# Engine loops of the local attention layers and of the first cross attention, written out with constants

**Trace summary.** How to read it: one execution, slowest core, us unless ns; L and a number is a source line. 1 busy time by engine, 2 the same in 40 slices (tenths; PEclk the granted TensorE clock), 3 DMA queues, 4 the chain that set the end, 5 groups by cost and what they waited for, 6 DMA issues and landing times.

```text
span 4134.0 us, 61789 instructions
## 1 busy us (share of the span) xinstructions
PE 3360.2 (81%) x20027; PEld 2141.6 (52%) x20027; DVE 2214.0 (54%) x5410; ACT 2119.7 (51%) x4353; POOL 623.3 (15%) x414
## 2 busy tenths in 40 slices
PE   6999999998766687787887887878858888278887
PEld 4666666665434365464564664655633333146665
DVE  3666656663333564664655646647536665743332
ACT  4545545553444465565664564655734666143333
POOL 1010100000000431332423314314211110000000
PEclk8999999999877888898898898889978999587778
DMA  1000000000001000000000000000002110000000
GB/s 58 12 6 8 12 6 12 8 4 16 28 8 34 1 15 8 7 16 12 1 16 12 1 16 12 3 19 9 1 18 33 26 28 5 5 26 2 2 0 26
DMA packets 41556, 55.04 MB, mean 13 GB/s; under 512 B 6653, under 2 KB 35081, under 8 KB 40425
## 3 DMA queue, kind: packets, MB, share of 16 engines
q1 hardware_dynamic: 41032, 51.64, 4.8%
q10 hardware_dynamic: 288, 0.46, 0.1%
HBM read 41.41 MB, written 0.52 MB: 10 GB/s over the span
## 4 chain that ended last, share of the span: by engine, by line
PE 37%; DVE 12%; ACT 10%; issue 8%; POOL 1%; ACTq 0%; SPq 0%; DVEq 0%; DMA 0%; POOLq 0%
PE psum L1991 3%; PE psum L283 3%; PE psum L1292 3%; PE psum L263 2%; ACT shared L2434 2%; PE psum L2033 2%; PE psum L2069 2%; PE psum L2057 2%; ACT shared L2420 2%; DVE shared L2238 2%; PE psum L2012 2%; PE psum L1240 2%; PE psum L2047 2%; PE psum L2071 1%; PE psum L2000 1%
## 5 line engine op out<-in xcount | busy, mean ns | idle before, releaser
L2434 ACT ACTIVATE shared<-shared 128x128 f32<-128x128 f32 (+1 forms) x768 | 383.2, 502 | 123.8 <-DVE shared L2273 122.8
L2268 DVE CUSTOM_DVE_ANT_0 shared<-psum,const 128x128 f32<-128x128 f32 (+1 forms) x768 | 204.0, 303 | 362.5 <-PE psum L2049 355.5
L1919 POOL TENSOR_TENSOR shared<-shared 128x1024 f32<-128x1024 f32 x96 | 225.8, 2352 | 1075.4 <-DVE shared L2238 707.1
L2443 ACT ACTIVATE shared<-psum 128x384 f32<-128x384 f32 x384 | 186.7, 486 | 290.2 <-PE psum L2057 290.2
L853 ACT ACTIVATE shared<-psum 128x512 f32<-128x512 f32 (+1 forms) x256 | 140.3, 548 | 365.4 <-PE psum L663 365.4
L750 DVE CUSTOM_DVE_ANT_0 shared<-psum,shared 128x1024 f32<-128x1024 f32 (+1 forms) x256 | 243.3, 988 | 149.8 <-PE psum L643 149.8
L1389 DVE TENSOR_REDUCE shared<-psum 128x1 f32<-128x1024 f32 (+1 forms) x256 | 243.5, 986 | 104.7 <-PE psum L1240 101.1
L1482 ACT ACTIVATE shared<-psum 128x512 f32<-128x512 f32 (+1 forms) x448 | 228.9, 570 | 93.1 <-PE psum L1251 92.7
L1991 PE MATMUL psum<-shared 128*128 128x512 f32 x384 | 233.0, 739 | 43.7 <-DVE shared L2238 37.5
L643 PE MATMUL psum<-shared 64*128 64x512 f32 (+1 forms) x1024 | 252.0, 532 | 18.7 <-DVE shared L742 16.2
L663 PE MATMUL psum<-ident,shared 128*128 128x128 f32 (+1 forms) x1664 | 243.5, 282 | 8.6 <-DVE shared L765 7.7
(11 more groups left out here) (326 smaller groups left out, 7243.8 us busy)
## 6 DMA issues: line engine op xcount, KB each, us to landing
shared<-in_lqkv SPq DMA_DIRECT2D x6, 1536.0 KB, 6.5
shared<-shared SPq DMA_DIRECT2D x366, 25.0 KB
shared<-in_w SPq DMA_DIRECT2D x32, 193.0 KB, 2.4
shared<-in_mask_i SPq DMA_DIRECT2D x4, 800.5 KB, 4.0
shared<-in_ctx SPq DMA_DIRECT2D x4, 768.0 KB
shared<-in_lwo SPq DMA_DIRECT2D x6, 512.0 KB, 3.9
shared<-in_w1e SPq DMA_DIRECT2D x18, 129.0 KB, 2.1
shared<-in_w2e SPq DMA_DIRECT2D x18, 128.0 KB, 2.1
```

What stands on the lines that cost most here:

```text
L1919: pool.tensor_tensor(k.qk_tok[:, x], k.rot1[:, x], k.rot2[:, x], ALU.add).then_inc(k.l_added, 1)
L2434: out = act.activation(k.l_probs[:, h % 4, o:o + w], k.l_masked[:, h % 4, c:c + w], ACT.Exp, bias=k.l_nmax[:, h % 4, t:t + 1], scale=k.l_r ...
```

**Timings so far.**

| what | value |
| --- | --- |
| median of 3 runs | 4116.4 us (4106.52 to 4118.19) |
| the profiled execution's own time | 4135.82 us |
| its span | 4134.0 us, 61789 instructions |
| TensorE matmuls busy | 3360.2 us, 81% |
| TensorE weight loads busy | 2141.6 us, 52% |
| VectorE busy | 2214.0 us, 54% |
| ScalarE busy | 2119.7 us, 51% |
| GpSimd busy | 623.3 us, 15% |
| chain of waits that ended last | PE 37%, VectorE 12%, ScalarE 10%, issue 8% |
| first cross attention | about 80 to 970 us of the span |
| local layers | about 1340 to 3060 us of the span |

**Reference program.**

```python
x = x + _L0_xattn_ref(_layernorm(x, axis=-1), ctx_1024, ctx_1024, mask_BxSxS2_bk1, ...)
...
x = x + _L1_ffn_ref(_layernorm(x, axis=-1), ...)
...
def _L0_xattn_ref(query, key, value, mask, Wq, Wk, Wv, bq, bk, bv, Wo, bo):
    ...                                     # q, k, v per head of 64
    scores = jnp.einsum('nhkd,nhjd->nhkj', q, k) / jnp.sqrt(jnp.float32(D))
    scores = jnp.where(mask[:, None, :, :], NEG, scores)
    attn = jax.nn.softmax(scores, axis=-1)
    y = jnp.einsum('nhkj,nhjd->nhkd', attn, v)
    ...
    return concat @ Wo + bo

def _L1_ffn_ref(...):
    def attn_layer(x, Wqkv, qs, ksc, Wo):
        ...                                 # 16 heads of 64
        q = l2norm(q) * qs
        k = l2norm(k) * ksc
        ...                                 # rotary tables
        out = local_attention(q, k, v)      # window of 32
        ...
        return out @ Wo
    for i in range(DEPTH):                  # DEPTH = 6
        x = attn_layer(shift_tokens(x), Wqkv[i], q_scale[i], k_scale[i], Wo[i]) + x
        x = ffn_layer(shift_tokens(x), ln_g[i], ln_b[i], W1[i], b1[i], W2[i], b2[i]) + x
    return x
```

**Modification.** Loops of the engines' programs become loops of the Python that writes the program: over sequences and head pairs in the first cross attention, on all five engines, and over the layers in the local layers. Every value waited for there is now a constant. The increments that followed those waits are dropped. Loops of the other blocks stay.

```diff
 def l0_slots(e, slot):
...
     def middle(n):
-        with e.Fori(0, L0_PAIRS // 2 - 1) as m:
+        for m in range(0, L0_PAIRS // 2 - 1):
             for j in range(2, 6):
                 slot(j, n * L0_PAIRS + m * 2, n, m * 2)
 
-    with e.Fori(0, NB - 1) as n:
+    for n in range(0, NB - 1):
         middle(n)
...
 def l0x_sync(sp, k):
...
-    with sp.Fori(0, NB) as n:
+    for n in range(0, NB):
         sp.wait_ge(k.a_fill, 2 * n + FREE)
-        sp.sem_inc(k.sync_turn, 1)
...
-        with sp.Fori(0, L0_PAIRS // 2) as pp:
+        for pp in range(0, L0_PAIRS // 2):
...
 def l0x_gpsimd(pool, k):
...
-    with pool.Fori(0, NB) as n:
+    for n in range(0, NB):
...
             dve.wait_ge(k.a_scores, 4 * s + 2 * half + a + 1)
-            dve.sem_inc(k.vector_turn, 1)
             dve.tensor_tensor_reduce(k.a_p[:, t, a, c0:c0 + w],
...
 def l1f_sync(sp, k):
     sp.wait_ge(k.res, RES["l1f"])
-    with sp.Fori(0, DEPTH) as i:
+    for i in range(0, DEPTH):
         sp.wait_ge(k.l_tab, i + FREE)
-        sp.sem_inc(k.sync_turn, 1)
...
     layer(0, [0])
-    with pool.Fori(0, DEPTH - 1) as i:
+    for i in range(0, DEPTH - 1):
         layer(i, range(1, NB + 1))
...
     layer(0, True, False)
-    with pe.Fori(0, DEPTH - 1) as i:
+    for i in range(0, DEPTH - 1):
         layer(i, False, False)
     layer(DEPTH - 1, False, True)
...
             dve.wait_ge(k.l_exp, H - 3 + FREE)
-            dve.sem_inc(k.vector_turn, 1)
             for c, w, t in ((0, K0, 0), (K0, K1, 1)):
...
-    with dve.Fori(0, DEPTH - 1) as i:
+    for i in range(0, DEPTH - 1):
         layer(i, False, False)
...
-    with act.Fori(0, DEPTH - 1) as i:
+    for i in range(0, DEPTH - 1):
         layer(i, False, False)
```

More of the change, by code:

```diff
@@ L575, in l0x_gpsimd @@
     pool.wait_ge(k.ctxT_ready, NG * NB + FREE)
-    with pool.Fori(0, NB) as n:
+    for n in range(0, NB):
         pool.wait_ge(k.a_v_psum, NG * L0_PAIRS * n + FREE)
-        pool.sem_inc(k.pool_turn, 1)
         pool.tensor_copy(k.a_ctx[:], k.ctxT[:, bass.ds(n * C, C)]).then_inc(k.a_ctx_ready, 1)
```

**Estimate beforehand.** It took TensorE as the cross attention's limit, back edges and clock as the local layers' loss. 42 us, about 4, 38, some 6 and 5 make 95 us, giving 4020 us, between 3980 and 4070.

**Effect.** The edit saved 1.6% of the run time.

The changed kernel takes 4050.14 us as the median of 4 runs (4047.87 to 4052.86), against 4116.43 us (4106.52 to 4118.19) before: ratio 0.9844, 95% interval 0.9827 to 0.9862. Its profiled execution has a span of 4046.1 us and its own time is 4047.87 us. The profiled execution of before took 4135.82 us, 19 us above its median, so differences between the two traces (87.9 us of span) come out larger than the 66 us that the timed runs show.

A forecast was written before the change was run, and what follows sets the result against it.

The forecast's parts named there:

- The local layers, forecast from their sixth layer: Six local layers: the already written-out sixth shows what the five looped ones become; first stretch 102.40 us against 112.81.
- three stretches: Local layer, from the previous layer's end to its three sequences' projections, the third to the feed-forward's output: 112.81, 58.18, 61.15 us looped.
- The pattern itself: Sixth local layer, written out with constants before the change: stretches of 102.40, 54.67 and 55.76 us for the same instructions.
- 42 us for four back edges: Local layers' loop: each of four back edges costs 10.4 us, through TensorE standing still 4.85 us and slow matmuls after.
- with the back edges alone: Whole kernel: 45 us would be left if the part owed to the clock came out differently.
- The increments and the tails, 6 us: Local layers: the layers' tails and the semaphore increments dropped on VectorE give some 6 us.
- The cross attention, 5 us: First cross attention, nearly 900 us: TensorE busy 97.89 of 100 us at full clock, so writing out gives 5 us.
- A slower kernel, given 0.03: Whole kernel: the chance, 0.03, that the change makes it slower.
- The sum, 95 us: Whole kernel: gains of back edges, first iteration, later stretches, tails and increments, and cross attention together, 95 us.
- third stretch: Local layers, third sequence up to the feed-forward's output: gains 3 to 5 us through the clock, five times.

**Why the prediction was right in the way and missed in the sizes.**

**Main cause.** The 66 us come for the most part from dropping, in the local attention layers, the register instructions that worked out the waited values on the engines that hand TensorE its operands, together with VectorE's increments. With the loops gone, but VectorE, ScalarE and GpSimd again working out their waited values from a register and VectorE's increments back, the kernel took 4096.4 us, ratio 0.996 to before; with registers on all four engines 4096.3 us, ratio 0.9951; with constants everywhere 4050.1 us, ratio 0.9844. So 1.16 of the 1.56 per cent hang on those register instructions and increments, and laying the bodies out straight, with the cross attention written out too, gives 0.49 per cent with the registers kept. VectorE (with its increments) alone gives back 0.73 points, ScalarE alone 0.58, TensorE alone 0.49, the increments alone 0.17: the parts are spread, and they do not add up. How much of each is delay and how much clock was not separated. Of the 48.3 us by which the local layers got longer with registers on the three engines, 25.0 us are idle time of TensorE and 23.4 us its busy time for the same matmuls.

**The local layers, forecast from their sixth layer: right in size.** The prediction took what constants give from the sixth layer, which was already written out before: 212.83 us for its three stretches against 232.14 us in a loop iteration. In the changed kernel a loop layer's three stretches took 212.57 us in the trace. The first layer gained 10.9 us between the traces, where some 11.5 us follow from the prediction's terms, and the next four 71.8 us, where some 72 us do. The stage as a whole gave 76.0 us, where about 90 us were forecast: the sixth layer lost 6.7 us, and the 6 us booked for increments and tails do not show beside the rest.

**The pattern itself moved.** The prediction took the sixth layer as fixed. In the changed kernel's trace its three stretches took 219.04 us, 6.2 us more, though its waits had constants before as well. Its clocks there were 0.93, 0.91 and 0.83, where they had been 0.92, 1.00 and 0.94. The same code got the slow clock at other places when other work had run before it, so part of the pattern's lead was luck of the clock.

**The step that failed: what the pattern's lead is made of, with 42 us for four back edges and 45 us left "with the back edges alone".** The prediction held the two forms of a layer to be the same instructions and named two causes for the difference, the back edge and the clock behind it. The same are only the instructions that count as busy: a loop iteration also ran 157 register instructions on VectorE, 172 on ScalarE and 178 on TensorE, the sixth layer at most 3. They were the main cause, together with VectorE's increments, and the sum has no term for them. It booked the whole difference of a layer's first stretch, 10.4 us, to the back edge. In the trace of before 5.0 us of that are TensorE's busy time, at a clock of 0.86 against 0.92, and of the 5.4 us of idle time the stall is 4.16 us (4.85 against 0.69 us). All four stalls hold 16.3 us. With no back edge in the local layers but registers kept, the kernel was 17 us below before (4096.3 against 4113.6 us), with about 6 us of the cross attention in it. With the loop kept and its closing branch hinted, the stall was gone (0.77 us), but the clock still fell to 0.50 just behind it, and the kernel took 4111.2 us, ratio 0.9999. The stall is real, 4.85 us cut to 0.69 with straight code and to 0.77 with the hint, but it is the smaller part of what writing out brought here.

**The increments and the tails, 6 us: not separated from the clock's play.** With VectorE's increments alone put back the kernel took 4061.3 us, 11 us more, at overlapping intervals of the ratios (0.9843 to 0.988 against 0.9827 to 0.9862).

**The cross attention, 5 us: right.** With that stage's loops put back, the local layers behind it began 5.7 us later in the trace. That kernel took 15 us more in all, but 13.3 us of its trace lie in the unchanged code of the local layers, at a clock of 0.89 instead of 0.91.

**A slower kernel, given 0.03, did not come about.** In the cross attention's straight code TensorE is busy 98.56 of 100 us, at a clock of 1.00, against 97.89 us with the loops.

**The sum, 95 us, against 66 us measured.** The traces differ by 87.9 us of span, near the sum. The trace of before was of an execution of 4135.82 us, 19 us above the kernel's median, with a mean clock of 0.886; thirty later runs of that kernel had 0.885 to 0.894 and none took more than 4124.97 us. So terms taken from that trace as differences of stretches were likely too large for the median kernel; how much each was, no run shows. Two smaller points: the sixth layer's lead in its third stretch is 5.4 us in the trace (61.15 against 55.76 us), where the sum used 3 to 5, and the 45 us left with the back edges alone do not follow from its terms (42 and the cross attention's 5 make 47). The range, 3980 to 4070 us, held the time because the sixth layer shows the effect of constants whatever its cause; by the causes that the prediction named, that was luck.

**What to carry to other kernels.**

In this kernel, where engines hand each other small pieces, waited values worked out from a loop's register cost more than the loop's jumps: with VectorE's increments 1.16 points of the ratio, where the four pauses hold 16.3 us, 0.4 per cent of the time. In another of the kind, count the register instructions in the body, which a table of busy instructions leaves out, and undo them on one group of engines at a time before crediting the back edge. A stretch that stands in the trace in both forms forecast well how long the changed stretch takes, but not why, and its clock changed when the work ahead of it did (here from 1.00 to 0.91 in the sixth layer's second stretch). Before subtracting rows of two traces, compare the profiled execution's time with the median of the timed runs; here 19 us lay between them.

**What the runs showed of the hardware that was not expected.**

With 780 to 885 register instructions back on one engine alone (30 to 33 us in all, medians of 32 to 40 ns for the plain ones), the kernel took about 20 to 30 us more (0.49 to 0.73 points of the ratio; on VectorE with its increments). With the register on TensorE alone its idle time fell (327.5 to 315.9 us) while its busy time for the same matmuls rose by 29.3 us at a clock of 0.89 instead of 0.91. So what such a change costs can show not as waiting but as slower matmuls. That run's local layers took 17.7 us more, though, which is near the 13.3 us that came without any change in them:

The unchanged code of these layers took 13.3 us more, of 1642.5 us, when only what ran ahead of it was altered.

A loop's closing branch held TensorE for 4.95 to 5.21 us each time that it jumped back, and the other engines for at most 0.07 us. With the hint instruction at the loop's head the pause at a back edge was 0.77 us on TensorE instead of 4.85 us, and the kernel's time did not change by it (ratio 0.9999, 0.9986 to 1.0011).
